# Decoder layer on eight cores: biases moved into the first row of centred weights, one turn of the maxima per tile, third normalisation on ScalarE

## The chip, the cores and the metric

One Trainium2 chip, eight cores. Each core runs the same program on an eighth of the batches (8 of 64) and holds all weights; nothing is exchanged between cores. The metric is device time in microseconds of the slowest core, the median of several runs. The engines of a core are TensorE (PE), VectorE (DVE), ScalarE (ACT), GpSimd (POOL) and SyncE (SP, which here only issues DMAs); 16 DMA engines serve the core.

## The reference

```python
x = x + attn(layernorm(x), w_qkv, b_qkv, w_fc, b_fc)       # 16 heads of depth 8, rope indexed by head, softmax
x = x + xattn(layernorm(x), ctx, ctx)                      # q * scan(r = 0.9 r + ctx*ctx)
x = x + ffn(layernorm(x), W1, b1, W2, b2, expert_W, expert_b)
# ffn: h = relu(x@W1+b1); e = argmax(softmax(h@W2+b2)); out = x@expert_W[e] + expert_b[e]
```

x is 64 x 64 x 128 and float32, so a core has 8 batches of 64 tokens. W1 is 128 x 64, W2 is 64 x 8, expert_W is 8 x 128 x 128. The layernorm has no gain and no shift: its output is (x - mean) / sqrt(var + eps), and the 128 values of a token sum to zero.

## The kernel before

A core's 512 tokens are four tiles of 128 tokens (two batches each), tokens in the 128 partitions. Each tile t goes through the same stages, and the four are interleaved by hand: every engine has one list of stage calls, `scores_a0(1)` and so on, written out in the order in which it runs them. An engine runs its list strictly in that order and stops at each call until the semaphores in it (`wait_ge`) are reached.

The stages of a tile: `stats1`, `mean1` (DVE), `widen1`, `root1` (POOL: variance + eps, then power -0.5), `norm1` (DVE for tile 0, POOL for the others), `xT_turn` (PE transpose, copied by ACT), `project_q`, `project_k`, `project_v` (PE), `hi`/`lo` (ACT and DVE split q and k in two float16 parts), `turn_q`/`turn_k` and their copies, `scores_a`/`scores_b` (heads in halves jj = 0 and 1) and `scores_T` (the transposed scores), `maximum(jj)` (DVE, L487), `mT_turn(jj)` (PE transpose of the maxima, L978) and `mT_copy(jj)` (ACT), `subtract(jj)` (PE), `exp(jj)` (ACT), `weigh(jj)` (PE), `invert`, `divide` (DVE), `attT_turn` and its copy, `project_out`, then `stats2` .. `gate`, `add2` (L514; its second factor `rstd` is made by `widen2`, `root2` on POOL) give `x2`. `stats3`, `mean3` (DVE), `widen3`, `root3` (POOL) and `norm3` (DVE, L519) lead to `x3T_turn`. `hidden`, `relu`, `logits`, then `route`, `candidates`, `foremost`, `one_hot` (DVE) make the mask of the chosen expert. `experts(n)` multiplies with two experts at a time (L1077). DVE masks experts 0 to 3, ACT masks experts 4 to 7 (`late_expert`, L770), and POOL (`fold4`, `fold2`, `fold1`) or PE (`sum_late`, L1085) adds them. The last output is stored by SP.

How biases come in before: as one more matmul into the same PSUM bank. `project` adds `one_row` x `b_sb` (L899, float32). The residual x is added by a matmul with the identity (L1022), the output bias as three bfloat16 rows (L1023), the expert biases likewise (`expert_bias`, L1066), and so the gate's b2 (L1045). b1 is the bias operand of `relu`. POOL prepares the three bfloat16 parts of each of these rows between its two groups of normalisation work (L189 to L297).

DMAs: SP issues 26 transfers and ACT one (`ident`). The weight transfers have 128 rows, one per partition; the large ones are `w_sb` (128 x 256 and 128 x 128), `C` (128 x 4 x 128) and `ew_sb` (128 x 8 x 128). `warm` (L862) keeps PE busy with matmuls on zeros, 28 of them ahead of the first real one.

Of the kernel before, what the change touches and what calls it, by code (L numbers as in the profile page):

```python
# [18 lines left out]
ALU = mybir.AluOpType  # L19
ACT = mybir.ActivationFunctionType  # L20
# [6 lines left out]
P = 128  # L27
# [31 lines left out]
def decoder_layer(nc, x, ctx_in, w_qkv, b_qkv, w_fc, b_fc, w1, b1, w2, b2, ew, eb, early, late_consts, lower, shift, out):  # L59
# [5 lines left out]
    with ExitStack() as stack:  # L65
# [6 lines left out]
        def sem(name):  # L72
# [53 lines left out]
        mx = sb("mx", [P, tiles, HALVES, 2 * QUADS])  # L126
        mT = sb("mT", [P, tiles, HALVES, P], F16)
# [6 lines left out]
        x2 = sb("x2", [P, tiles, P])  # L134
        xn3 = sb("xn3", [P, tiles, P])
# [6 lines left out]
        folded = sb("folded", [P, tiles, HALF_EXPERTS, P])  # L142
# [28 lines left out]

        def column(ap):
            return ap.rearrange("(n a) -> n a", a=1)


# [11 lines left out]
        def take(eng, src, above, c, rows):  # L187
            marks = lower_sb[0:rows, 2 * (rows > BPARTS) + c:2 * (rows > BPARTS) + c + 1]
            return eng.tensor_scalar(above[:, c, :], src, marks, None, ALU.mult)  # L189
# [4 lines left out]
        def _(sp):  # L194
            sp.dma_start(X[:, 0, :], x_t[0]).then_inc(x_in[0], 16)
            sp.dma_start(w_sb[:, 0:2 * P], w_qkv[:, 0:2 * P]).then_inc(w_in, 16)
            sp.wait_ge(S["pad_b"], 1)
            sp.dma_start(b_sb[0:BPARTS, :], row(b_qkv[0:2 * P]).to_broadcast([BPARTS, 2 * P])).then_inc(b_in, 16)
            sp.dma_start(X[:, 1, :], x_t[1]).then_inc(x_in[1], 16)
            sp.dma_start(lower_sb[:, :], lower).then_inc(lower_in, 16)  # L200
            sp.dma_start(w_sb[:, 2 * P:], w_qkv[:, 2 * P:]).then_inc(wv_in, 16)
            sp.dma_start(X[:, 2, :], x_t[2]).then_inc(x_in[2], 16)
            sp.wait_ge(S["pad_shift"], 1)
            sp.dma_start(shift_sb[0:2 * QUADS, :, :], shift).then_inc(shift_in, 16)
            sp.dma_start(X[:, 3, :], x_t[3]).then_inc(x_in[3], 16)
# [3 lines left out]
            sp.dma_start(bv_sb[:, :], column(b_qkv[2 * P:3 * P])).then_inc(fc_in, 16)  # L209
            sp.dma_start(b_fc_sb[:, :], row(b_fc).to_broadcast([BPARTS, P])).then_inc(fc_in, 16)  # L210
            for c in range(BPARTS):
                sp.dma_start(eb_sb[EXPERTS * c:EXPERTS * c + EXPERTS, :], eb).then_inc(eb_in, 16)
            sp.wait_ge(S["pad_ffn"], 3)
# [1071 lines left out]
```

## Time and profile before

| | us |
|---|---|
| median of 3 runs (lowest, highest) | 53.51 (53.45, 53.63) |
| the profiled execution, its own time | 53.62 |
| its span, first to last instruction, slowest core | 51.8 (cores 51.6 to 51.8) |
| PE busy | 45.6 (88%) |
| DVE busy | 32.2 (62%) |
| ACT busy | 25.0 (48%) |
| POOL busy | 26.5 (51%) |
| data moved by DMA | 1.88 MB, mean 36 GB/s |
| TensorE's granted clock | 1.000 on seven cores, 0.992 on one |

The span is the time between the first and the last instruction of one execution; the device time holds 1.8 us more around it. Busy shares are averages over stages that have different limits, so the views by stretch and by time are read beside them. A queue's share is the time its packets took, as a share of what 16 DMA engines have in the span.

### The profile page before, as it was taken

How to read it: one execution, taken by the hardware profiler on the slowest of the kernel's cores; microseconds unless marked ns; L12 is line 12 of the kernel's file. 1: busy time of each engine (PE TensorE's matmuls, PEld its weight loads, DVE VectorE, ACT ScalarE, POOL GpSimd, SP SyncE). 2: the span in 40 equal slices, each digit the busy share in tenths (PEclk: the TensorE clock that was granted, in tenths of full speed). 3: DMA queues.
4: the chain of work that ended last, by engine and by line, in shares of the span. 5: the costliest groups of instructions: out<-in, count | busy, mean ns of one | idle time of the engine just before them, and what ended most of it. 6: DMA issues, size and time to landing. Idle time of an engine off the chain costs nothing.

```text
span 51.8 us, 1809 instructions; the slowest of 8 cores (51.6 to 51.8 us)
## 1 busy us (share of the span) xinstructions
PE 45.6 (88%) x666; PEld 35.5 (69%) x666; DVE 32.2 (62%) x105; ACT 25.0 (48%) x76; POOL 26.5 (51%) x60
## 2 busy tenths in 40 slices
PE   1999979985999999999999999999899986978910
PEld 1777776652779897789985997867788824673900
DVE  3963567355050498358745779466966968878830
ACT  1820057600699446990799214750693082372500
POOL 5004279997999980613004050514039399979000
PEclk9999999999999999999999999999999999999999
DMA  0637494139300000000000000000000000100111
GB/s 0 137 59 157 117 167 107 13 78 230 102 9 0 0 13 0 0 0 13 0 0 0 25 0 0 0 6 13 0 0 0 0 0 0 51 0 0 51 51 51
DMA packets 4014, 1.88 MB, mean 36 GB/s; under 512 B 768, under 2 KB 4006, under 8 KB 4006
## 3 DMA queue, kind: packets, MB, share of 16 engines
q1 hardware_dynamic: 3862, 1.71, 14.5%
q8 instruction: 5, 0.08, 0.6%
q10 hardware_dynamic: 144, 0.07, 0.4%
q14 instruction: 3, 0.02, 0.2%
HBM read 1.51 MB, written 0.26 MB: 34 GB/s over the span
## 4 chain that ended last, share of the span: by engine, by line
PE 38%; DVE 20%; POOL 14%; issue 7%; DMA 7%; SPq 4%; ACT 4%; DVEq 1%; POOLq 0%
DMA X<-in_x_dram 7%; PE ps_c L1007 6%; POOL rstd L315 5%; POOL xn L321 4%; DVE x L514 3%; DVE mine L561 3%; PE ps_k L1077 3%; PE ps_e L988 3%; DVE mx L487 2%; PE ps_s L911 2%; PE ps_c L1085 2%; PE ps_d L873 2%; PE ps_s L929 2%; POOL kv L301 2%; PE ps_e L969 2%
## 5 line engine op out<-in xcount | busy, mean ns | idle before, releaser
L308 POOL TENSOR_TENSOR ve<-mv,eps_sb 128x1 f32<-128x1 f32 x12 | 2.3, 191 | 19.0 <-DVE mv L460 19.0
L862 PE MATMUL ps_d<-still 128*128 128x256 f16 x42 | 8.0, 345 | 1.2 <-DVE still L409 1.0
L315 POOL TENSOR_TENSOR rstd<-ve,half 128x1 f32<-128x1 f32 x12 | 6.8, 563 | 0.8 <-POOL ve L308 0.2
L862 PEld LDWEIGHTS ps_d<-still 128*128 128x128 f16 x42 | 5.0, 125 | 3.0 <-DVE still L409 1.0
L487 DVE TENSOR_REDUCE mx<-ps_s 128x8 f32<-128x512 f32 x8 | 5.1, 685 | 1.9 <-PE ps_s L929 1.9
L1007 PEld LDWEIGHTS ps_c<-V,ET 128*64 128x64 f32 x128 | 4.1, 137 | 1.1 <-issue 0.8
L739 ACT ACTIVATE ET<-ps_e 128x512 f32<-128x512 f32 x8 | 4.7, 612 | 0.2 <-PE ps_e L988 0.2
L1007 PE MATMUL ps_c<-V,ET 128*64 128x18 f32 x128 | 4.6, 213 | 0.0
L1077 PE MATMUL ps_s<-ew_sb,x3T 128*128 128x256 f32 x16 | 4.4, 388 | 0.0
L770 ACT ACTIVATE mine<-ps_s,mask 128x128 f32<-128x128 f32 x8 | 2.3, 370 | 3.4 <-DVE mask L543 3.4
L745 ACT COPY attT<-ps_c 128x128 f32<-128x128 f32 x4 | 1.1, 268 | 5.1 <-PE ps_c L1015 5.1
L929 PE MATMUL ps_s<-qkT 32*64 32x64 f16 x128 | 3.5, 195 | 0.0
L969 PE MATMUL ps_e<-qkT 32*64 32x64 f16 x128 | 3.3, 192 | 0.0
L476 DVE TENSOR_TENSOR parts<-ps_k,parts 128x256 f16<-128x256 f32 x4 | 1.7, 424 | 2.6 <-ACT parts L712 2.5
L770 ACT ACTIVATE mine<-ps_k,mask 128x128 f32<-128x128 f32 x8 | 2.8, 377 | 1.0 <-DVE mask L543 1.0
L514 DVE SCALAR_TENSOR_TENSOR x<-gated,rstd,x 128x128 f32<-128x128 f32 x4 | 2.3, 584 | 1.5 <-POOL rstd L315 1.5
L703 ACT COPY xT<-ps_q 128x128 f32<-128x128 f32 x4 | 1.1, 280 | 4.1 <-PE ps_q L886 4.1
L733 ACT ACTIVATE mT<-ps_s 8x128 f16<-8x128 f32 x8 | 1.9, 262 | 2.1 <-PE ps_s L978 2.0
L1077 PEld LDWEIGHTS ps_s<-ew_sb,x3T 128*128 128x128 f32 x16 | 2.7, 191 | 0.2
L969 PEld LDWEIGHTS ps_e<-qkT 32*64 32x64 f16 x128 | 2.8, 107 | 0.0
L495 DVE RECIPROCAL rec<-ps_c 128x16 f32<-128x16 f32 x4 | 1.0, 255 | 2.7 <-PE ps_c L1007 2.6
L929 PEld LDWEIGHTS ps_s<-qkT 32*64 32x64 f16 x128 | 2.4, 105 | 0.4 <-issue 0.2
(141 smaller groups left out, 119.9 us busy)
## 6 DMA issues: line engine op xcount, KB each, us to landing
ew_sb<-in_L_ffn_expert_W_dram SPq DMA_DIRECT2D x1, 512.0 KB, 5.5
X<-in_x_dram SPq DMA_DIRECT2D x4, 64.0 KB, 3.2
C<-in_ctx_dram SPq DMA_DIRECT2D x1, 256.0 KB, 4.0
out_dram<-O SPq DMA_DIRECT2D x4, 64.0 KB, 1.5
w_sb<-in_L_attn_w_qkv_dram SPq DMA_DIRECT2D x1, 128.0 KB, 3.5
late_sb<-in_late_dram SPq DMA_DIRECT2D x1, 68.0 KB, 3.7
ident<-in_early_dram ACTq DMA_DIRECT2D x1, 64.0 KB, 2.1
w_sb<-in_L_attn_w_qkv_dram SPq DMA_DIRECT2D x1, 64.0 KB, 2.6
```

Of the source, the lines that this page charges most:

```text
L308: g.tensor_tensor(ve[:, n - 1, t, :], mv[:, n - 1, t, 1:2], eps_sb[:, :], ALU.add).then_inc(S[f"ve{n}"], 1)
L315: g.tensor_tensor(rstd[:, n - 1, t, :], ve[:, n - 1, t, :], half[:, :], ALU.pow).then_inc(S[f"rstd{n}"], 1)
L321: g.tensor_scalar(xn1[:, t, :], X[:, t, :], mv[:, 0, t, 0:1], rstd[:, 0, t, :], ALU.subtract, ALU.mult).then_inc(S["xn1_pool"], 1)
L487: v.tensor_reduce(mx[:, t, jj, :], ps_s[jj][:, :].rearrange("p (h s) -> p h s", s=T), AX_X, ALU.max).then_inc(S[f"mx{jj}"], 1)
L514: v.scalar_tensor_tensor(out=x2[:, t, :], in0=gated[:, t, :], scalar=rstd[:, 1, t, :], in1=x1[:, t, :], op0=ALU.mult, op1=ALU.add).then_in ...
L739: sc.activation(ET[:, t, jj, :, :].rearrange("p g t -> p (g t)"), ps_e[jj][:, :], ACT.Exp, scale=SCALE).then_inc(S[f"exp{jj}"], 1)
L770: sc.activation(mine[:, t, e, :], ps_y[t][1][:, P * i:P * i + P], ACT.Copy, scale=mask[:, t, e:e + 1]).then_inc(S["late"], 1)
L862: mm(ps[:, 0:WARM_COLS], still[:, 0:P], still[:, :], start=True, stop=True)
L929: return mm(ps[tok, at:at + T], qkT[rows, t, 0, g, tok], qkT[rows, t, 1, g, tok], stop=False, skip_group_check=True, **how)
L969: last = mm(ps_e[jj][T * h2:T * h2 + T, at:at + T], qkT[rows, t, 1, g, tok], qkT[rows, t, 0, g, tok], start=(g == 0 and b == 0), stop=Fals ...
L1007: last = mm(ps_c[tok, VCOL * pair:VCOL * pair + VCOL], ET[:, t, jj, g, tok], V[:, t, b, VCOL * pair:VCOL * pair + VCOL], start=True, stop= ...
L1077: mm(ps_y[t][half][:, two], x3T[:, t, :], ew_sb[:, 2 * n:2 * n + 2, :].rearrange("p e n -> p (e n)"), start=False, stop=True, skip_group_c ...
```

## The change

1. **Biases.** With inputs that sum to zero over the 128 features, x . w is the sum over features 1 to 127 of x_k (w_k - w_0). So every weight matrix is centred on chip (each row less row 0), column 0 of the normalised tile is set to the constant 1 (`xn1`, `xn3`), and row 0 of the weights holds the bias. For that the raw rows 1 to 127 are loaded into one buffer, the bias into its row 0, and row 0 of the matrix is loaded into rows 1 to 127 of a second buffer by a broadcast (`w_raw`/`w_row`, `w1_raw`/`w1_row`, `ew_raw`/`ew_row`). A subtraction makes the weights: `center_qk` on DVE, `center_v`, `center_1` and `center_e(0..3)` on POOL. All bias matmuls of `project` and of the experts go, and the POOL chain that prepared their rows. b2 is a 65th row of `w2_sb`, fed by a hidden unit that is always 1.
2. **Residual.** `with_bias` (POOL) makes `Xb` = X + b_fc; `add1` (DVE) adds it to the projection and writes `x1`; the identity matmul, the row matmul and `x1_copy` (ACT) go. `stats2` then reads `x1`.
3. **Maxima.** Both halves' maxima are turned by one `mT_turn` and copied once; `subtract(jj)` uses a shift matrix for each half.
4. **Third normalisation** on ScalarE: `shift3` (POOL) makes -mean x rstd, `norm3` on ACT scales and shifts.
5. **Experts 0 to 3** of all tiles are added up by DVE's `select`; `fold4` and `product` go, and POOL stores tile 2 as well.
6. **Order.** The lists of all engines are written anew.

The core of the diff:

```diff
-            sp.dma_start(w_sb[:, 0:2 * P], w_qkv[:, 0:2 * P]).then_inc(w_in, 16)
+            sp.dma_start(w_raw[1:P, 0:2 * P], w_rest[:, 0:2 * P]).then_inc(w_in, 16)
+            sp.dma_start(w_raw[0:1, 0:2 * P], row(b_qkv[0:2 * P])).then_inc(w_in, 16)
...
-            sp.dma_start(ew_sb[:, :, :], ew.rearrange("e k n -> k e n")).then_inc(ew_in, 16)
+            sp.dma_start(ew_raw[1:P, :, :], e_rows[1:P]).then_inc(ew_in, 16)
+            sp.dma_start(ew_raw[0:1, :, :], eb.rearrange("(a e) n -> a e n", a=1)).then_inc(ew_in, 16)
+            sp.dma_start(ew_row[1:P, :, :], e_rows[0:1].to_broadcast([P - 1, EXPERTS, P])).then_inc(ew_in, 16)
...
+            act.dma_start(w_row[1:P, 0:2 * P], w_qkv[0:1, 0:2 * P].to_broadcast([P - 1, 2 * P])).then_inc(w_in, 16)
...
+            def center_e(n):
+                two = slice(2 * n, 2 * n + 2)
+                pool.wait_ge(ew_in, 48)
+                pool.wait_ge(S["row_e"], 1)
+                g.tensor_tensor(ew_sb[:, two, :], ew_raw[:, two, :], ew_row[:, two, :], ALU.subtract).then_inc(S["w_e"], 1)
...
+            def center_qk(_):
+                dve.wait_ge(w_in, 48)
+                dve.wait_ge(S["row_qkv"], 1)
+                v.tensor_tensor(w_sb[:, :], w_raw[:, 0:2 * P], w_row[:, 0:2 * P], ALU.subtract).then_inc(S["w_qk"], 1)
...
+            def add1(t):
+                dve.wait_ge(S["fc_ps"], t + 1)
+                dve.wait_ge(S["xb"], t + 1)
+                v.tensor_tensor(x1[:, t, :], ps_c[:, 2 * P:3 * P], Xb[:, t, :], ALU.add).then_inc(S["x1"], 1)
...
-                    mm(ps, xT[:, t, :], w_sb[:, cols], start=True, stop=False)
-                    last = mm(ps, one_row[:, :], b_sb[:, cols], start=False, stop=True)
-                    last.then_inc(S[name], 1)
+                    mm(ps, xT[:, t, :], w_sb[:, cols], start=True, stop=True).then_inc(S[name], 1)
...
-                mm(ps_c[:, 2 * P:3 * P], attT[:, t, :], wfc[:, :], start=True, stop=False)
-                mm(ps_c[:, 2 * P:3 * P], ident, X[:, t, :], start=False, stop=False)
-                mm(ps_c[:, 2 * P:3 * P], ones_rows[:, :], o_rows[:, :], start=False, stop=True).then_inc(S["fc_ps"], 1)
+                pe.wait_ge(fc_in, 32)
+                mm(ps_c[:, 2 * P:3 * P], attT[:, t, :], wfc[:, :], start=True, stop=True).then_inc(S["fc_ps"], 1)
```

What moves on POOL, between `square_ctx` (kv) and the second normalisation of tile 0 (the first `ve` that waits for `s_mv2`), before:

```order
L301 TENSOR_TENSOR kv<-C 128x512 [waits c_in]
L189 TENSOR_SCALAR o_above<-b_out,lower_sb 3x128 [waits lower_in,s_b_out]
L189 TENSOR_SCALAR eb_above<-eb_sb,lower_sb 24x128 [waits lower_in,eb_in]
...
L260 TENSOR_TENSOR eb_all<-eb_rows,lower_sb 24x1024 [waits s_pad_eb,s_eb_rows]
...
L279 TENSOR_TENSOR b_rows<-b_rest,b_above 3x8 [waits s_pad_rows,s_b2_above]
L308 TENSOR_TENSOR ve<-mv,eps_sb 128x1 [waits s_mv2,s_eps]
L315 TENSOR_TENSOR rstd<-ve,half 128x1 [waits s_ve2]
```

and now:

```order
L256 TENSOR_TENSOR kv<-C 128x512 [waits c_in]
...
L252 TENSOR_TENSOR Xb<-X,b_fc_all 128x128 [waits fc_in,x_in3]
L241 TENSOR_TENSOR w_sb<-w_raw,w_row 128x64 [waits s_pad_ffn,s_row_1,ffn_in]
L247 TENSOR_TENSOR ew_sb<-ew_raw,ew_row 128x256 [waits s_row_e,ew_in] x4
L263 TENSOR_TENSOR ve<-mv,eps_sb 128x1 [waits s_mv2,s_eps]
L270 TENSOR_TENSOR rstd<-ve,half 128x1 [waits s_ve2]
```

The small row work is replaced by work on 128 partitions, and four instructions that wait for the expert weights (`ew_in`) now stand ahead of `widen2(0)`.

What moves on SP, the transfers of the weights, before (24 and 3 and 8 rows are the small ones):

```order
L196 DMA w_sb<-in_L_attn_w_qkv_dram 128x256
L198 DMA b_sb<-in_L_attn_b_qkv_dram 3x256 [waits s_pad_b]
L199 DMA X<-in_x_dram 128x128
L200 DMA lower_sb<-in_lower_dram 24x12
L201 DMA w_sb<-in_L_attn_w_qkv_dram 128x128
...
L214 DMA w_sb<-in_L_ffn_W_dram 128x64 [waits s_pad_ffn]
...
L218 DMA ew_sb<-in_L_ffn_expert_W_dram 128x8x128
```

and now (ACT issues a `w_row` of 127 x 256 beside these):

```order
L183 DMA w_raw<-in_L_attn_w_qkv_dram 127x256
L184 DMA w_raw<-in_L_attn_b_qkv_dram 1x256
L185 DMA X<-in_x_dram 128x128
L186 DMA w_raw<-in_L_attn_w_qkv_dram 127x128
L187 DMA w_raw<-in_L_attn_b_qkv_dram 1x128
L188 DMA w_row<-in_L_attn_w_qkv_dram 127x128
...
L198 DMA w_raw<-in_L_ffn_W_dram 127x64
...
L200 DMA w_row<-in_L_ffn_W_dram 127x64
...
L204 DMA ew_raw<-in_L_ffn_expert_W_dram 127x8x128
L205 DMA ew_raw<-in_L_ffn_expert_b_dram 1x1024
L206 DMA ew_row<-in_L_ffn_expert_W_dram 127x8x128
```

Every weight matrix but `wfc` and `w2_sb` now comes as two transfers of 127 rows.

What moves on DVE at tile 0's first statistics, before:

```order
L454 BN_STATS st<-X 128x6 [waits x_in0]
L460 BN_AGGR mv<-st 128x2 [waits s_st1]
L465 TENSOR_SCALAR xn<-X,mv,rstd 128x128 [waits s_rstd1]
L454 BN_STATS st<-X 128x6 [waits x_in1]
L460 BN_AGGR mv<-st 128x2 [waits s_st1]
```

and now:

```order
L403 BN_STATS st<-X 128x6 [waits x_in0]
L380 TENSOR_TENSOR w_sb<-w_raw,w_row 128x256 [waits s_row_qkv,w_in]
L414 BN_AGGR mv<-st 128x2 [waits s_st1]
L403 BN_STATS st<-X 128x6 [waits x_in1]
L419 TENSOR_SCALAR xn<-X,mv,rstd 128x127 [waits s_rstd1]
```

`center_qk`, which waits for the weights of q and k, stands between the statistics and the mean of tile 0.

## Rows read from the trace of the kernel before

**Rows 1.** The page, part 3: queue, packets, MB, share of 16 engines' span

```profile
DMA packets 4014, 1.88 MB, mean 36 GB/s; under 512 B 768, under 2 KB 4006, under 8 KB 4006
q1 hardware_dynamic: 3862, 1.71, 14.5%
q10 hardware_dynamic: 144, 0.07, 0.4%
```

**Rows 2.** DMA view of 11 to 14.5 us, while the expert weights land

```profile
q1 hardware_dynamic: 1014, 0.51, 56.6%
```

**Rows 3.** DMA view of 43 to 52 us, the four output stores

```profile
q1 hardware_dynamic: 576, 0.26, 9.7%
out_dram<-O SPq DMA_DIRECT2D x4, 64.0 KB, 1.5
```

**Rows 4.** By stretch: us, busy of PE, PEld, DVE, ACT, POOL, granted clock, DMA share, GB/s

```profile
1.00:2.00 1.00, 0.96 (x5) 0.71 (x6) 0.97 (x6) 0.84 (x1) 0.34 (x2) 1.00 0.10 25
2.00:3.00 1.00, 1.00 (x7) 0.69 (x6) 0.91 (x4) 0.54 (x2) 0.00 (x0) 1.00 1.08 191
...
13.40:35.40 22.00, 21.86 (x467) 18.56 (x465) 13.02 (x38) 14.38 (x42) 10.07 (x24) 1.00 0.03 6
35.40:47.60 12.20, 10.82 (x62) 7.98 (x61) 9.88 (x33) 5.42 (x21) 8.21 (x15) 1.00 0.02 5
```

**Rows 5.** Chain that ended last, start and length: before kv, and at the end

```profile
11.21 1.02 POOL kv L301
...
12.27 1.13 PE ps_d L873 x2
13.39 0.22 PE ps_s L978 x2
...
13.84 0.22 PE ps_k L899 x2
...
19.76 0.22 PE ps_c L1022 x2
19.98 0.06 PE ps_c L1023
...
49.58 0.29 DVE O L574
```

**Rows 6.** Timeline of DVE: start, length, line, operation

```profile
3.87 0.29 DVE L454 BATCH_NORM_STATS2 st<-X 128x6 f32<-128x128 f32 x1
...
21.97 0.35 DVE L514 SCALAR_TENSOR_TENSOR x<-gated,rstd,x 128x128 f32<-128x128 f32 x1 [0.52 <-POOL rstd L315]
...
25.00 0.28 DVE L500 TENSOR_TENSOR att<-ps_c,rec 128x128 f32<-128x128 f32 x1
...
39.28 1.28 DVE L514 SCALAR_TENSOR_TENSOR x<-gated,rstd,x 128x128 f32<-128x128 f32 x1 [0.51 <-POOL rstd L315]
```

**Rows 7.** Timeline of PE

```profile
25.41 0.27 PE L1015 MATMUL ps_c<-ident,att 128*128 128x128 f32 x1
...
27.46 0.66 PE L911 MATMUL ps_s<-w_v,xT 128*64 128x128 f32 x8
28.05 0.39 PE L1066 MATMUL ps_k<-eb_all,ones_rows 128*128 128x512 bf16 x1
28.28 0.38 PE L1066 MATMUL ps_q<-eb_all,ones_rows 128*128 128x512 bf16 x1
...
34.26 1.11 PE L1007 MATMUL ps_c<-V,ET 128*64 128x18 f32 x32
```

**Rows 8.** Groups of instructions: count, busy us, mean ns of one, idle before

```profile
L315 POOL TENSOR_TENSOR rstd<-ve,half 128x1 f32<-128x1 f32 x12 | 6.8, 563 | 0.8 <-POOL ve L308 0.2
...
L337 POOL TENSOR_TENSOR folded<-mine 128x256 f32<-128x256 f32 x1 | 0.7, 722 | 0.2 <-ACT mine L770 0.2
```

**Rows 9.** Timeline of POOL, around the slow x2 of tile 3

```profile
39.16 1.26 POOL L328 TENSOR_TENSOR folded<-mine 128x512 f32<-128x512 f32 x1
```

More of the change, by code:

```diff
@@ new lines, in clear, with center_v @@
+                g.memset(ew_row[0:1, :, :], 0.0).then_inc(S["row_e"], 1)
+            def center_v(h2):
+                pool.wait_ge(wv_in, 48)
+                pool.wait_ge(S["row_qkv"], 1)
+                pool.wait_ge(S["pad_wv"], 1)
+                to, raw, first_row = (a.rearrange("p (g h d) -> p h g d", h=2, d=DEPTH)[:, h2]
+                                      for a in (w_v[:, h2, :], w_raw[:, 2 * P:], w_row[:, 2 * P:]))
+                g.tensor_tensor(to, raw, first_row, ALU.subtract).then_inc(S["w_v"], 1)
@@ L353, in _ @@
             root1(0)
+            center_v(0)
             widen1(1)
+            center_v(1)
             root1(1)
@@ L380, in _ @@
             root3(0)
+            shift3(0)
             widen2(1)
@@ L384, in _ @@
             root3(1)
+            shift3(1)
             widen2(2)
@@ L630, in _ @@
             mean3(1)
-            invert(2)
-            divide(2)
-            norm3(1)
-            max0(3)
-            max1(3)
+            add1(2)
+            route(0)
             stats2(2)
+            candidates(0)
             mean2(2)
+            foremost(0)
             gate(2)
-            add2(2)
-            stats3(2)
-            mean3(2)
+            one_hot(0)
             invert(3)
             divide(3)
-            route(0)
-            norm3(2)
-            candidates(0)
-            foremost(0)
-            one_hot(0)
-            product(0)
+            add2(2)
+            select0(0)
+            stats3(2)
+            select1(0)
+            mean3(2)
+            select2(0)
+            add1(3)
+            select3(0)
             stats2(3)
@@ L676, in _ @@
             select2(3)
-            add3(2)
             select3(3)
@@ L1053, in bank_free @@
                 elif t == 1:
-                    pe.wait_ge(S[f"mT{half}"], tiles)
+                    pe.wait_ge(S["mx1" if half else "mT"], tiles)
                 elif half:
@@ new lines, in _ @@
+            turn_k(2)
+            scores_T0(1)
+            subtract1(1)
+            subtract0(1)
+            project_out(0)
+            xT_turn(3)
+            scores_a1(2)
+            scores_a0(2)
+            idle(ps_d, "rs", 1, 1)
+            scores_b1(2)
+            scores_b0(2)
+            scores_T1(2)
+            project_q(3)
+            project_k(3)
+            weigh0(1)
+            weigh1(1)
+            project_v(3)
+            mT_turn(2)
+            turn_q(3)
+            turn_k(3)
```

603 lines of the change are left out of this document (243 added, 360 removed).

## Prediction

> **What bounds the kernel now.** Read the stretches first [rows 4]: from 13.4 to 35.4 us PE is busy for 21.86 of 22.00 us, so work taken from PE there shortens the run. Before that the chain runs over POOL to kv (11.21 to 12.23 us) and the decay matmul behind it [rows 5]; after it over short steps of DVE, ACT and PE to O's end at 49.58 + 0.29 = 49.87 us [rows 5]. DMA plays no part in this: its share is 0.03 from 13.4 us on [rows 4]. That is what to look at in this change, since it alters the shape of nearly every weight transfer.
>
> **How many DMA engines a transfer gets.** ACT's queue has one transfer, `ident` with 128 rows, and 144 packets [rows 1]: 128 of data and 16 more, one for each engine that took part. SP's queue has 3862 packets [rows 1]. Its data packets follow from the code, one per row and contiguous piece: X and the stores 1024 together, `w_sb` for q and k 128 and for v 128, C 512, late 128, `wfc` 128, bv 128, w1 128, b1 and w2 64 each, `ew_sb` 1024, and 3 + 24 + 8 + 3 + 24 + 3 = 65 for the transfers of few rows; in all 3521. So 3862 - 3521 = 341 are the additional ones. Eighteen transfers have 64 or 128 rows: 18 x 16 = 288. The other 53 belong to the eight transfers with 3, 24, 8, 3, 8, 8, 8 and 3 rows. With one engine per row up to 16 they would have 57, with always 16 they would have 128; 3 + 12 + 8 + 3 + 8 + 8 + 8 + 3 = 53 fits only if 24 rows run on 12 engines, the largest number up to 16 that divides the rows. For 127, a prime, that number is 1. The Trainium skill, "DMA: Bandwidth & Descriptors", section "Why a DMA increments its semaphore by 16 and not by 1", states this rule and names 127 partitions as a case that gets one engine. By that rule the trace's count of 53 agrees; no transfer of before has so many rows on so few engines.
>
> So I take it that each of the eight 127-row transfers runs on a single engine, and that all eight share the same one; the second half no row shows, and rival B prices the other case. The same section states that a transfer takes the lowest-numbered engines, by which they would share one.
>
> **Part 1, the transfers (on the path).** Bytes: per row 1024 (q, k) + 512 (v) + 256 (w1) + 4096 (experts) = 5888, twice (raw and row), x 127 = 1.50 MB, or 2921 packets of 512 B. Price of a packet on its engine: while the expert weights land, 56.6% of 16 engines for 3.5 us over 1014 packets is 31.3 ns [rows 2]; in the stores 9.7% x 16 x 9 us over 576 packets is 24.3 ns, or 27.3 ns if the 64 small ones among them cost nothing [rows 3]. The first is with all engines loading, the second with little traffic, which is nearer to one lone engine: I take 27.3, ends 24.3 and 31.3. 2921 x 27.3 = 79.7 us (71.0 to 91.4). Data begins at about 2.0 us [rows 4]. That engine also carries a sixteenth of the 128-row loads ahead (772 KB / 16 = 97 packets, 2.6 us). From the last packet to the semaphore at most the 1.5 us of a store's whole landing [rows 3]; I take 1.0. Expert weights complete at 2.0 + 79.7 + 2.6 + 1.0 = **85.3 us** (75 to 98), instead of 5.5 us after an issue at 9.9.
>
> Earlier points on the way: the q and k weights are 508 packets' worth, so `center_qk` can start at about 2.0 + 13.9 + 1 = 17 us, where tile 0's mean now stands behind it on DVE (its statistics were at 3.87 [rows 6]); the v weights land 7 us later. All that delays tile 0 by some 17 us, and is hidden by the wait for the experts.
>
> **Who waits.** On POOL `center_e(0..3)` stand ahead of `widen2(0)` and `root2(0)`. DVE's list then stops at `add2(0)`, which needs that `rstd`, and with `divide(1)` behind it; PE stops at `attT_turn(1)`, ACT at its copy. What is done by then: attention of tiles 0 and 1 up to `weigh`, tile 2's and 3's projections and turns, `x1` of tile 0. From tile 0's statistics to its `add2` the trace has 3.87 to 21.97, 18 us [rows 6]; from the v weights at 24 us that is 42 us. From there to 85 us all four engines idle.
>
> **After the weights.** Four POOL subtractions of 128 x 256 at 0.72 [rows 8] (nearest row: an add of that shape) = 2.9 us; widen 0.19 and gap 0.1, root 0.56 [rows 8], 0.85 together; `add2` 0.35 [rows 6] and `divide(1)` 0.28 [rows 6] = 0.63. So `attT_turn(1)` is at 85.3 + 4.4 = 89.7 us. Before it stood at 25.41 [rows 7], and O ended at 49.87: 24.46 us. Of this is already done: turns of q and k of tile 3 (0.45) and `project_v(3)` (0.60 [rows 7]). Taken from PE up to `weigh1(3)` (34.26 + 1.11 = 35.4 [rows 7]): two out-projections' identity and row matmuls 2 x 0.28 [rows 5], two of the maxima turns at 0.11 [rows 5], four expert biases at 0.22 [rows 7] = 1.7. Moved behind `weigh(3)`: two expert matmul pairs, 0.87; added: logits(0) and three idle matmuls, 0.6. Sum -3.0, so 21.5. The end stage I leave as it was: `add1` costs 0.29 (as O's add [rows 5]) for 0.28 of matmuls saved; `shift3` adds some 0.2 to each tile, four `select` instead of one `product` 0.7 on DVE for tiles 0 and 1, against a shorter collision: x2 of tile 3 took 1.28 instead of 0.35 us [rows 6] because `fold4`, 1.26 us, had begun just before it [rows 9], and `fold2`, which takes its place, is 0.72 [rows 8]. O ends at 89.7 + 21.5 = 111.2. The last store and the end add 51.8 - 49.87 = 1.9, and what lies around the span 53.62 - 51.8 = 1.8: **114.9 us**.
>
> **Clock.** The granted clock is 1.00 in every stretch [rows 4], with PE never idle for more than a microsecond. Now PE idles for over 40 us. No row prices that: it may cost nothing, or PE's work behind the wait, some 18 us of it busy, may run longer, at most twice as long. I take 2 us, since most of the rest is latency of other engines: **117**. The Trainium skill, "TensorE: Matmul & The Clock Gate", Part 1, states that an idle array falls from 2.4 to 1.2 GHz and comes back after sustained work. No run here shows it so far; by it the 2 us would be spent in scores and weighing of tiles 2 and 3.
>
> The sum is made against the profiled execution (53.62); the median of before is 0.1 lower.
>
> **Parts 2 to 6** (residual, maxima, ScalarE's norm, selects) are in the sum above; what they save on PE counts only behind the wait.
>
> **Rivals.**
> - *A: the 127 rows are spread over 16 engines.* Then the loads end at about 18 us (twice the bytes of the 2.4 us in which experts landed) and nothing waits for them. The sum: start +1.1 (DVE waits for the weights ahead of tile 0's mean, and two `center_v` stand among POOL's normalisations, which lead to kv); PE in the middle: 6 bias matmul pairs x 0.22, 3 x 0.28, 4 turns x 0.11, 4 expert biases x 0.22 [rows 5, 7], less five idle matmuls 0.5 = 2.9, and tile 1's projections (0.45) move into the wait for kv: -3.4; end -0.4. That gives 53.6 - 2.7 = 50.9, faster. It decides at one question: whether the count 53 says what I read in it. Chance 9%.
> - *B: single engines, but different ones, or one that is quicker when alone.* The experts' two transfers side by side, 1016 x 27.3 ns = 27.7 us from about 11 us on, would land at 39 and give 71; a lone engine at half the packet price gives some 77 to 97. The lowest price in any row is `ident`'s, 0.4% x 16 x 51.8 us / 144 = 23 ns [rows 1]. Chance 6%.
> - *C: one engine, and PE keeps half clock for the rest*: up to 18 us more than 115, and with the upper packet price (+12): above 134. Chance 4%.
> - *D: gains and losses of A cancel*: within 0.3%. 1%.
>
> **Numbers.** The forecast, one engine at 24 to 31 ns a packet and the clock short, has 80%: 98 to 134 us, predicted 117. Faster 9%, within 0.3% (about what a measurement of this kernel can tell from no change) 1%, slower 90%. The range leaves out A, B and the far part of C.
>
> **What would show it.** A DMA share near 1/16 = 0.06 from about 5 us on to 83 us, at about 18 GB/s; `ew_row` landing over 70 us after its issue; `center_qk` at 15 to 17 us; the first `center_e` at 75 to 98; one idle time of DVE and PE of 40 us or more put down to POOL's rstd and behind it the DMA; then some 25 us from `center_e` to O. It is wrong if the expert weights land before 30 us, if `widen2(0)` does not wait for `center_e`, or if the rest behind the wait takes clearly more than 26 us, which would be the clock's or my walk's fault.

## The result, and the profile after

The changed kernel takes 115.06 us (median of 4 runs, 114.44 to 115.85) against 53.48 us before (median of 4, 53.45 to 53.63): 2.151 times as long (95% interval 2.135 to 2.168). The profiled execution took 115.52 us; its slowest core has a span of 113.7 us, the others 109.5 to 112.0. Times are medians over all runs of a kernel; a ratio with an interval leaves out runs in a slower state that some executions show. The forecast was 117 us, range 98 to 134.

The page of the kernel after, slowest core, parts 2 and 3 (slices of 2.8 us), beside [rows 1]:

```profile
PE   6930000539999994000000000000059999999791
POOL 6000002059920000000000000001940233247650
PEclk9997555555559999855555555555555555559999
DMA  1000000361100100000000000000000000000001
...
q1 hardware_dynamic: 4908, 2.38, 7.7%
q10 hardware_dynamic: 272, 0.20, 0.6%
```

All engines stand still from 44 to 79 us, and before that from about 8 to 18 us. ScalarE's queue (q10) had 144 packets for `ident` [rows 1]; now 272, that is 127 of data and one additional: one DMA engine. The two halves of the q and k weights are issued on two queues, `w_raw` by SP and `w_row` by ACT. The DMA view of 8 to 14 us, with both under way (and then the v weights), has these rows:

```profile
DMA packets 140, 0.13 MB, mean 22 GB/s; under 512 B 3, under 2 KB 140, under 8 KB 140
...
q10 hardware_dynamic: 70, 0.07, 3.6%
q1 hardware_dynamic: 70, 0.06, 3.2%
```

The two queues take turns, packet for packet, and together they have 6.8% of 16 engines and 22 GB/s, what one engine alone has later on: they share one engine. While the expert weights load, the DMA view of 50 to 78 us has this row, to be held against the 56.6% of [rows 2]:

```profile
q1 hardware_dynamic: 1186, 0.61, 7.2%
```

1186 packets in 28 us are 23.6 ns for one, one behind the other; 0.61 MB in that time are again 22 GB/s.

Waits of the kernel after (engine, line, waited for: us in total, times, longest):

```profile
POOL ew_sb L247 <- DMA ew_row<-in_L_ffn_expert_W_dram: 47.2, 1, 47.2
...
DVE x L468 <- POOL rstd L270: 39.6, 1, 39.6
PE ps_c L943 <- DVE att L454: 39.5, 1, 39.5
...
DVE w_sb L380 <- DMA w_raw<-in_L_attn_b_qkv_dram: 15.4, 1, 15.4
```

Read upwards: DVE stands at `center_qk` (L380) for 15.4 us; later PE waits for DVE's `divide(1)`, DVE for POOL's root, POOL for the DMA. The timelines of the same core (start, length, line, operation) give the order, the last two rows beside the `add2` and `attT_turn(1)` of [rows 6, 7]:

```profile
18.53 0.43 DVE L380 TENSOR_TENSOR w_sb<-w_raw,w_row 128x256 f32<-128x256 f32 x1 [15.44 <-DMA w_raw<-in_L_attn_b_qkv_dram]
...
79.27 2.77 POOL L247 TENSOR_TENSOR ew_sb<-ew_raw,ew_row 128x256 f32<-128x256 f32 x4 [47.24 <-DMA ew_row<-in_L_ffn_expert_W_dram]
82.00 0.19 POOL L263 TENSOR_TENSOR ve<-mv,eps_sb 128x1 f32<-128x1 f32 x1
82.27 0.56 POOL L270 TENSOR_TENSOR rstd<-ve,half 128x1 f32<-128x1 f32 x1
...
82.93 0.35 DVE L468 SCALAR_TENSOR_TENSOR x<-gated,rstd,x 128x128 f32<-128x128 f32 x1 [39.58 <-POOL rstd L270]
...
83.54 0.47 PE L943 MATMUL ps_c<-ident,att 128*128 128x128 f32 x1 [39.54 <-DVE att L454]
```

From the expert weights to `attT_turn(1)` are 4.3 us, and from there to the end of O (111.44 + 0.29, against 49.58 + 0.29 in [rows 5]) 28.2 us. By stretch (columns as in [rows 4]):

```profile
10.00:30.00 20.00, 6.98 (x94) 5.38 (x95) 3.75 (x14) 2.23 (x6) 6.74 (x14) 0.50 0.20 48
...
50.00:100.00 50.00, 16.34 (x187) 13.27 (x187) 7.70 (x31) 5.07 (x15) 8.14 (x19) 0.50 0.04 13
...
84.00:96.00 12.00, 11.89 (x175) 10.15 (x176) 4.68 (x19) 4.27 (x11) 3.65 (x10) 0.50 0.01 3
100.00:105.00 5.00, 4.88 (x23) 4.36 (x24) 3.38 (x15) 2.79 (x11) 3.22 (x7) 0.80 0.04 13
105.00:113.70 8.70, 5.48 (x34) 3.99 (x32) 5.34 (x19) 3.53 (x13) 3.56 (x8) 1.00 0.09 26
```

The granted clock is at its half level from 50 to 100 us, though PE has been busy again since 83.5; from 84 to 96 us, the row of that stretch, PE is busy for 11.89 of 12 us. In 100 to 105 us it is 0.80, so it was at half for 2 us more, some 18 us of renewed work in all. Before the change it was 1.00 in every stretch [rows 4].

One view was not expected. SyncE's own queue (start, length of the issue):

```profile
5.65 8.96 SPq L187 DMA_DIRECT2D w_raw<-in_L_attn_b_qkv_dram  x1
...
28.54 0.26 SPq L204 DMA_DIRECT2D ew_raw<-in_L_ffn_expert_W_dram  x1
28.84 23.34 SPq L205 DMA_DIRECT2D ew_raw<-in_L_ffn_expert_b_dram  x1
52.22 0.26 SPq L206 DMA_DIRECT2D ew_row<-in_L_ffn_expert_W_dram  x1
```

An issue that follows a transfer of 127 rows can take long: 8.96 and 23.34 us here, 1.67 to 5.16 us behind the others, instead of about 0.4. So these loads also hold up everything behind them on the queue: X of tile 2 is issued at 14.95 us, C at 21.33. The last of these issues shows once more that the engine is the same: `ew_row` is on the queue from 52.48 us on, while `ew_raw` runs until 54.8 (the one packet of 4 KB behind it, the expert biases, stands in the DMA view of 54.5 to 55.5 us), and from 52.4 to 53.4 us there are 42 packets, the one engine's number, and not twice that.

### The profile page after: what moved, and what is told of

Its sections match the earlier page's. It is cut to its first block, busy times and chain, and to the rows that moved or that the text cites. A ratio compares the mean times of both kernels' runs of the same rounds, so it can differ in the third digit from the quotient of the medians.

```text
span 113.7 us, 1720 instructions; the slowest of 8 cores (109.5 to 113.7 us)
## 1 busy us (share of the span) xinstructions
PE 53.4 (47%) x624; PEld 41.6 (37%) x624; DVE 29.6 (26%) x107; ACT 24.5 (22%) x69; POOL 25.4 (22%) x63
## 3 DMA queue, kind: packets, MB, share of 16 engines
q1 hardware_dynamic: 4908, 2.38, 7.7%
## 4 chain that ended last, share of the span: by engine, by line
issue 49%; PE 19%; DMA 15%; POOL 9%; DVE 3%; ACT 1%; SPq 1%; POOLq 0%; DVEq 0%
DMA w_raw<-in_L_attn_b_qkv_dram 15%; PE ps_c L935 3%; POOL rstd L270 2%; PE ps_s L993 2%; PE ps_q L993 2%; POOL ew_sb L247 2%; PE ps_e L917 2%; PE ps_k L993 2%; PE ps_c L948 1%; PE ps_d L965 1%; PE ps_e L899 1%; POOL Xb L252 1%; PE ps_c L1001 1%; POOL ve L263 1%; POOL kv L256 1%
## 5 line engine op out<-in xcount | busy, mean ns | idle before, releaser
L943 PE MATMUL ps_c<-ident,att 128*128 128x128 f32 x4 | 1.6, 397 | 39.5 <-DVE att L454 39.5
L943 PEld LDWEIGHTS ps_c<-ident,att 128*128 128x128 f32 x4 | 0.8, 194 | 39.9 <-DVE att L454 39.7
L247 POOL TENSOR_TENSOR ew_sb<-ew_raw,ew_row 128x256 f32<-128x256 f32 x4 | 2.8, 724 | 47.2 <-DMA ew_row<-in_L_ffn_expert_W_dram 47.2
L799 PE MATMUL ps_d<-still 128*128 128x256 f16 x43 | 9.5, 380 | 1.0 <-DVE still L360 1.0
L820 PE MATMUL ps_q<-ident,xn 128*128 128x128 f32 x4 | 1.5, 367 | 13.8 <-DVE xn L419 13.8
L935 PE MATMUL ps_c<-V,ET 128*64 128x18 f32 x128 | 6.0, 243 | 0.0
L935 PEld LDWEIGHTS ps_c<-V,ET 128*64 128x64 f32 x128 | 5.6, 181 | 1.0 <-issue 0.7
L380 DVE TENSOR_TENSOR w_sb<-w_raw,w_row 128x256 f32<-128x256 f32 x1 | 0.4, 426 | 15.4 <-DMA w_raw<-in_L_attn_b_qkv_dram 15.4
L899 PE MATMUL ps_e<-qkT 32*64 32x64 f16 x128 | 4.3, 220 | 0.0
L841 PE MATMUL ps_s<-w_v,xT 128*64 128x128 f32 x32 | 3.2, 328 | 2.1 <-POOL w_v L235 2.1
L993 PE MATMUL ps_q<-ew_sb,x3T 128*128 128x256 f32 x8 | 3.7, 554 | 0.0
```

The lines of the kernel that those rows point to most:

```text
L247: g.tensor_tensor(ew_sb[:, two, :], ew_raw[:, two, :], ew_row[:, two, :], ALU.subtract).then_inc(S["w_e"], 1)
L799: mm(ps[:, 0:WARM_COLS], still[:, 0:P], still[:, :], start=True, stop=True)
L841: last = mm(ps_s[1][T * h2:T * h2 + T, at:at + P], xT[:, t, T * b:T * b + T], w_v[:, h2, :], start=True, stop=True)
L899: last = mm(ps_e[jj][T * h2:T * h2 + T, at:at + T], qkT[rows, t, 1, g, tok], qkT[rows, t, 0, g, tok], start=(g == 0 and b == 0), stop=Fals ...
L935: last = mm(ps_c[tok, VCOL * pair:VCOL * pair + VCOL], ET[:, t, jj, g, tok], V[:, t, b, VCOL * pair:VCOL * pair + VCOL], start=True, stop= ...
L943: nc.tensor.transpose(ps_c[:, 3 * P:4 * P], att[:, t, :], ident).then_inc(S["attT_ps"], 1)
```

## Experiments

Twelve kernels ran, each beside fresh runs of the kernel before (53.5 to 53.7 us median). T stands for the theory of the prediction: 127 rows run on one DMA engine, all these transfers run on the same one, and POOL's `center_e` passes the wait on to all engines. `PIECES` is `[(1, 16), (16, 128)]` wherever it stands.

### Which transfers, and how many engines

**e1_split**: every transfer of 127 rows cut in two.

```diff
-            sp.dma_start(ew_raw[1:P, :, :], e_rows[1:P]).then_inc(ew_in, 16)
+            for a, z in PIECES:
+                sp.dma_start(ew_raw[a:z, :, :], e_rows[a:z]).then_inc(ew_in, 16)
...
-                pool.wait_ge(ew_in, 48)
+                pool.wait_ge(ew_in, 80)
```

> The kernel after with every transfer of 127 rows cut in two, rows 1 to 15 and rows 16 to 127; nothing else changes but the counts that are waited for. Theory T (a transfer runs on as many DMA engines as the largest number up to 16 that divides its rows, so 127 rows run on one): 15 and 112 rows run on 15 and 16 engines, the expert weights land before 20 us, nobody waits for them, and the time is rival A's of the prediction, 50.9 us (49.5 to 53). Rival R1 (the new orders and waits are the cost: center_e ahead of the second normalisation on POOL, center_qk ahead of the mean on DVE): the bytes and the orders are the same, so the long wait of POOL stays and the time is above 100 us. Rival R2 (the doubled bytes of the weights are the cost, whatever their shape): likewise above 100 us.

Measured: 57.5 us (53.74 to 59.71, 8 runs). The page of the quickest run and two of its cores:

```profile
q1 hardware_dynamic: 5118, 2.38, 20.3%
q10 hardware_dynamic: 302, 0.20, 4.2%
...
core 3: 51.9 us, clock 0.934
core 4: 49.0 us, clock 1.000
```

The same bytes, orders and waits in half the time: R1 and R2 fall. The experts land later than expected, at 21.2 to 22.6 us on the eight cores of that run, and POOL waits 3.9 to 6.9 us for them, but PE's waits don't grow by it. Of the 64 core spans in the eight runs the least is 49.0 and the median 50.6 us (before: 51.6), so a core that keeps its clock is at rival A's 50.9 less the 1.8 around the span. But the time is that of the slowest core, and in seven of the eight runs one to four are at 53 to 58 us. That part of the expectation missed; the fourth group below is about it.

**e2_experts_split** and **e3_experts_127**: the cut for the experts alone, and for all but the experts.

> Only the two expert transfers are cut in rows 1 to 15 and 16 to 127; those of q, k, v and W1 keep 127 rows. Theory T: the start is as in the kernel after (center_qk at 18.5 us, center_v at 23.9), since 762 packets of 512 B lie ahead on the one engine; then nothing waits for the experts, and the time is rival A's 50.9 plus the lag of tile 0, some 17 us: 68 (65 to 74). If the one engine costs only through the experts: near 51. Rival R1: above 100.

> The counterpart: all transfers are cut but the two of the experts, which keep 127 rows. Theory T: the start is quick, the experts' 2032 packets begin at about 8 us and take 24.8 ns each on one engine, 50.4 us, so center_e starts at about 60; behind it the kernel after needed 4.3 us to attT_turn(1) and 28.2 to the end of O, 3.8 follow: 60 + 36 = 96 (92 to 101). If q, k and v had queued on another engine than the experts, the saving against after would be none: 115.

Measured: e2 75.8 us (74.94 to 77.41, 3 runs), e3 96.04 us (one run). Centring of the experts in both, on the slowest core:

```profile
39.82 2.76 POOL L250 TENSOR_TENSOR ew_sb<-ew_raw,ew_row 128x256 f32<-128x256 f32 x4 [7.67 <-DMA ew_row<-in_L_ffn_expert_W_dram]
```

```profile
63.13 2.77 POOL L253 TENSOR_TENSOR ew_sb<-ew_raw,ew_row 128x256 f32<-128x256 f32 x4 [46.05 <-DMA ew_row<-in_L_ffn_expert_W_dram]
```

and the issue of the experts' first transfer in e3, to be held against the 28.54 of after:

```profile
11.61 0.25 SPq L210 DMA_DIRECT2D ew_raw<-in_L_ffn_expert_W_dram  x1
```

e3: the time was as expected, by two errors that cancel: the experts landed 3 us later than expected, and the rest took 29.1 us instead of 32.5 (the clock was back at full from about 77 us on, after some 10 us of renewed work). Against after the experts land 16 us earlier (63.1 for 79.3). But they are also issued 16.9 us earlier (11.61 for 28.54), since the loads of q, k, v and W1, cut in two, no longer hold up SyncE's queue, and that alone gives the saving. The expectation that different engines would save nothing didn't reckon with this, so e3 doesn't tell whether the experts share an engine with q, k and v. That the loads share one is shown in after itself, by the two queues' rows of 8 to 14 us and by `ew_row`, which brings no second stream beside `ew_raw`. e2: `center_qk` at 18.7 us and `center_v` at 24.0 as expected, but the time is 7.8 us above the 68 and outside the range. The expectation took the experts to be early; they are issued behind SyncE's held-up queue, POOL still waits 7.7 us for them, and on the slowest core the granted clock is 0.53 over 10 to 30 us and 0.66 over 40 to 60. So T holds for the part of each (the start's lag stays, the long wait for the experts goes), and the queue's hold-up is a cost of its own.

**e6_divisors**: as e3, with the experts' rows cut so that their numbers have other divisors.

```diff
-            sp.dma_start(ew_raw[1:P, :, :], e_rows[1:P]).then_inc(ew_in, 16)
+            for a, z in [(1, 9), (9, 128)]:
+                sp.dma_start(ew_raw[a:z, :, :], e_rows[a:z]).then_inc(ew_in, 16)
...
-            sp.dma_start(ew_row[1:P, :, :], e_rows[0:1].to_broadcast([P - 1, EXPERTS, P])).then_inc(ew_in, 16)
+            for a, z in [(1, 5), (5, 128)]:
+                sp.dma_start(ew_row[a:z, :, :], e_rows[0:1].to_broadcast([z - a, EXPERTS, P])).then_inc(ew_in, 16)
```

> As e3_experts_127, but the experts' rows are cut otherwise: ew_raw in rows 1 to 8 (8 rows) and 9 to 127 (119 = 7 x 17 rows), ew_row in rows 1 to 4 (4 rows) and 5 to 127 (123 = 3 x 41 rows). By the largest divisor up to 16 they get 8, 7, 4 and 3 engines. The 952 packets of 119 rows then take 136 x 24.8 ns = 3.4 us, the 984 of 123 rows 328 x 24.8 ns = 8.1 us; if they share engines with what lies ahead, the experts are complete at about 25 us (issue at 13 to 15) and nothing waits long: time 54 to 60, with the start's clock as in e1. If the rule were otherwise and any odd number of rows runs on one engine: about 96, as e3. If the number were always 16 but for primes: as e1, with the experts at 21 us. The additional packets of the queue tell the number of engines: 8 + 7 + 4 + 3 = 22 for these four, against 15 + 16 + 15 + 16 = 62 in e1, so 5118 - 40 = 5078 packets.

Measured: 63.1 us (one run), and the page's count:

```profile
q1 hardware_dynamic: 5078, 2.38, 17.2%
```

5078 to the packet, that is 8 + 7 + 4 + 3 engines for 8, 119, 4 and 123 rows. The other kernels fit as well: after has seven transfers of one engine where e1 has pairs of 15 and 16, and 5118 - 7 x 30 = 4908; e2 has 4968, e3 5058. The experts are complete at 25.7 to 27.6 us, as by the 8.1 us for 123 rows on three engines. The time missed its 54 to 60: POOL waits 8.6 to 11.1 us for the experts, on the slowest core PE then waits 3.3 us at `attT_turn(1)`, and the clock is at half behind it for a second time. The Trainium skill, "DMA: Bandwidth & Descriptors", section "Why a DMA increments its semaphore by 16 and not by 1", gives the largest divisor up to 16; these four transfers agree, and so do all 127-row ones. That the engines taken are the lowest-numbered is stated in that section of the Trainium skill too; the runs show only that the transfers of 127 rows share one.

### Who passes the wait on

**e5_center_late**: the centring of the experts moved on POOL, the transfers left alone.

```diff
-            center_e(0)
-            center_e(1)
-            center_e(2)
-            center_e(3)
             widen2(0)
...
             root2(2)
+            center_e(0)
+            center_e(1)
+            center_e(2)
+            center_e(3)
             widen3(2)
```

> The kernel after with center_e(0) to (3) moved on POOL from ahead of widen2(0) to behind root2(2); the transfers stay on one engine. The prediction's step that these four instructions hold up all four engines from add2(0) on: then the second normalisation of tiles 0 to 2 and the scores and weighing of tiles 2 and 3 run before 60 us, beside the load, and only the experts and tile 3's rest come after 79.3 us: 2.8 for center_e, then some 15 to 18 us to the end (the last stretch of before, from 35.4 to 49.9 us, with x2 of tile 3 still to make): 100 to 104 instead of 115. If they wait for the experts in another way too (PE's list), 115.

Measured: 101.97 us (one run). The waits and the timeline:

```profile
PE ps_q L993 <- POOL ew_sb L247: 29.7, 1, 29.7
...
POOL ew_sb L247 <- DMA ew_row<-in_L_ffn_expert_W_dram: 26.8, 1, 26.8
```

```profile
78.94 2.77 POOL L247 TENSOR_TENSOR ew_sb<-ew_raw,ew_row 128x256 f32<-128x256 f32 x4 [26.81 <-DMA ew_row<-in_L_ffn_expert_W_dram]
...
97.92 0.29 DVE L520 TENSOR_TENSOR O<-ps_c,mine 128x128 f32<-128x128 f32 x1 [0.21 <-PE ps_c L1001]
```

The experts land as late as in after, PE's long stop is now at `experts0(0)`, and 13 us of work have moved beside the load. The step on POOL's order is confirmed, and by its size (100 to 104 expected).

### What the clock costs

**e4_warm**, then **e9_bridge**: PE kept busy with zeros during its wait of 39.5 us.

```diff
             turn_k(3)
+            warm(ps_d, 345)
+            idle(ps_d, "w_e", 1, 32)
             attT_turn(1)
```

(e9; e4 has `warm(ps_d, 340)` alone.)

> The kernel after, with 340 more matmuls on zeros ahead of attT_turn(1), where PE waits for 39.5 us; at 0.107 us each they take 36 us and end before the wait does. The work behind the wait is the same. If the clock that had fallen to half is what made this part 28.2 us long instead of 21.5: that part goes back to about 22, and the time to 109 (107 to 111). If the clock costs nothing and the walk was short of work: 115, within 1.

> e4_warm with the bridge carried through: 345 matmuls on zeros ahead of attT_turn(1), then a wait for the first centred experts and 32 more (3.4 us). In e4 PE was again without work for 2.8 to 4.0 us while POOL centred the experts, and the clock was at 0.50 from about 84 to 92 us or longer on every core; so e4 didn't hold what its expectation needed. If the clock is what lengthens the part behind the wait: it takes 22 us instead of 28.2, and the time is 109 (107 to 110.5). If not: 114 to 115.

Measured: e4 114.05 us (111.09 to 116.2, 4 runs), inconclusive, since PE's second gap let the clock fall again. e9 110.06 us (109.71 to 110.2, 4 runs), 2.053 times before (2.045 to 2.061). PE and DVE in e9, slowest core:

```profile
44.05 41.32 PE L799 MATMUL ps_d<-still 128*128 128x256 f16 x377
85.21 0.27 PE L943 MATMUL ps_c<-ident,att 128*128 128x128 f32 x1
...
106.02 0.29 DVE L520 TENSOR_TENSOR O<-ps_c,mine 128x128 f32<-128x128 f32 x1 [0.21 <-PE ps_c L1001]
```

The part behind the wait takes 106.31 - 85.21 = 21.1 us at full clock, against 28.2 in after. Not all of these 7.1 us need be the clock's: PE comes 1.7 us later than in after, at the end of the zeros, while `center_e` began 0.6 us earlier (78.67), so what POOL and DVE do meanwhile is done when PE starts. O ends 5.4 us earlier than in after (106.31 for 111.73), or 4.8 without those 0.6. So the half clock costs between 4.8 and 7.1 us; the time fell by 5.0. The Trainium skill, "TensorE: Matmul & The Clock Gate", Part 1, states that an idle array falls to 1.2 GHz; the granted clock of 0.50 in 50 to 78 us, where PE did nothing, agrees. The same part of the Trainium skill states that sustained work brings the clock back; here it was back after some 18 us of work in after and some 10 in e3.

### Can the split version be made faster than before?

**e7_warm_start** is e1 with `WARM_START` 40 instead of 26. **e8_start** is e1 with the loads of v on ScalarE's queue and a start in another order:

```diff
             stats1(0)
-            center_qk(0)
             mean1(0)
-            stats1(1)
             norm1(0)
+            center_qk(0)
+            stats1(1)
...
             xT_turn(0)
+            warm(ps_d, 8)
             project_q(0)
             project_k(0)
+            warm(ps_d, 4)
             project_v(0)
```

> e1_split with 40 instead of 26 matmuls on zeros ahead of the first transpose. In e1 they end at 6.1 us, and the transpose waits for the weights of q and k by way of center_qk: it starts at 7.4 us on a core that keeps its clock (span 49.0 us) and at 8.8 on the slowest, whose clock is at 0.50 from about 9 to 14 us. Theory T2 (the clock falls because PE has nothing to do in this gap, and this is what keeps e1 from 50.9 us): 14 more at 0.107 us fill to about 7.8, the clock holds on most cores, and the time falls from 57.5 to about 52.5 (51 to 55); the cores that were at 49.0 lose 0.5. Rival: the doubled loads, whose share of the DMA engines is 0.7 to 1.0 at that time, slow the cores by themselves, and the clock only follows: 57, within 1.

> e1_split with a better start: the loads of the v weights issued on ScalarE's queue instead of SyncE's (so X of tiles 1 to 3 is issued 2.7 us earlier), tile 0's mean and normalisation ahead of center_qk on DVE, the statistics of tile 1 ahead of center_v on POOL, and 8 matmuls on zeros behind the first transpose and 4 ahead of project_v, so that PE has no gap above about 0.6 us. Theory T2: the first transpose moves from 7.4 to about 6.4 us, the clock holds, span 48 to 49, time 50 to 51.5: below before. Rival (DMA share is the limit): above 53.

Measured: e7 54.85 us (52.67 to 60.09, 6 runs), within its range; 32 of its 48 core spans have a clock of 0.99 or more, against 15 of 64 in e1, and the median core is at 50.5. So the gap at the start did cost clock, though the times of e1 and e7 overlap and two of e7's runs are at 59 and 60. e8 59.34 us (57.29 to 67.0): missed, although its first transpose is earlier. In the profiled run the fastest core has a span of 48.6, and the slowest has this:

```profile
17.46 0.37 PE L908 MATMUL ps_e<-qkT 32*64 32x64 f16 x12
21.23 0.24 PE L908 MATMUL ps_e<-qkT 32*64 32x64 f16 x3 [3.39 <-issue]
```

PE stops in the middle of the 16 matmuls of one stage, for nothing that the profile names ("issue"), and the clock is at 0.70 in 20 to 24 us and 0.50 in the 4 us after. Such a stop can't be a semaphore of the program, since all 16 stand behind one set of waits. The DMA view has one 16 KB packet of instructions on the slowest core at 18 to 20 us, on the fastest at 14 to 16 us.

**e10_late_experts**: e8 with the expert weights later and POOL's order changed.

```diff
+            sp.wait_ge(S["mT"], 1)
             for a, z in PIECES:
                 sp.dma_start(ew_raw[a:z, :, :], e_rows[a:z]).then_inc(ew_in, 16)
...
+            sp.wait_ge(S["exp1"], 1)
             for a, z in PIECES:
                 sp.dma_start(ew_row[a:z, :, :], e_rows[0:1].to_broadcast([z - a, EXPERTS, P])).then_inc(ew_in, 16)
```

> e8_start with the two expert transfers issued late (the raw rows behind the first mT copy, the repeated row behind the first exp of tile 0, some 15 and 18 us), center_e moved on POOL to behind root2(0) and behind shift3(0), where POOL waits for DVE anyway, and kv made ahead of tile 3's normalisation. Theory T3: what made e8 slow (59.3 us, its slowest core waits 3.4 us at the second scores_T with no releaser in the profile, and its packet of instructions of 16 KB lies at 18 to 20 us instead of 14 to 16) is that the loading of PE's instructions queues behind the expert weights on the DMA engines, and after such a gap the clock is at half. With the expert weights later this packet lies ahead of them: no wait without a releaser above 0.5 us, span 47.5 to 49, time 50 (49 to 52). Rival (the instructions come late whatever is loaded, or the next packet is hit by the later weights): spread as in e8, above 54.

Measured: 62.7 us (60.14 to 63.65, 6 runs): the rival's second form. The first packet of instructions now comes at 12 to 16 us on all cores, ahead of the weights; but the next one meets them. PE's timeline of the slowest core:

```profile
23.62 0.19 PE L910 MATMUL ps_e<-qkT 32*64 32x64 f16 x1
28.24 0.53 PE L910 MATMUL ps_e<-qkT 32*64 32x64 f16 x13 [4.43 <-issue]
```

All eight cores have such a stop, of 0.7 to 5.0 us. T3's remedy fails; for its mechanism e12 has the evidence.

**e11_own_row** (on e7) and **e12_own_row_start** (on e8, with e10's order on POOL and early weights): the experts' row 0 is loaded once and spread inside the core.

```diff
+            sp.dma_start(ew_top[:, :].rearrange("a (e n) -> a e n", e=EXPERTS), e_rows[0:1]).then_inc(top_in, 16)
...
-                sp.dma_start(ew_row[a:z, :, :], e_rows[0:1].to_broadcast([z - a, EXPERTS, P])).then_inc(ew_in, 16)
+                sp.dma_start(ew_row[a:z, :, :].rearrange("p e n -> p (e n)"), ew_top[0:1, :].unsqueeze(1).to_broadcast([1, z - a, EXPERTS * P])).then_inc(ew_in, 16)
```

> e7_warm_start with the repeated row of the experts copied inside the core: row 0 of the eight expert matrices (4 KB) is loaded once, and from there it is sent to rows 1 to 127 of ew_row, instead of being read 127 times from the chip's memory by every core. In e7 and e1 the last 600 or so packets of the loads (from 18 to 22 us) move at some 160 in a microsecond and have a price of about 40 ns (36.1% of 16 engines for 2 us over 318 packets, 36 ns; 50.9% over 336, 48 ns) against 27.3 before. Theory T4 (all cores reading the same 4 KB is what makes this tail long, and it holds up the packet of PE's instructions): the experts are complete at about 18 us instead of 21 to 22, packets from the core's own memory are of 4 KB, and the spread between cores and the cases above 55 us go: 52 (51 to 53.5). Rival (a copy inside the core reads one partition only and is as slow or slower): experts after 22 us and 55 or more.

> The same copy of the row on e8_start, with the orders on POOL of e10_late_experts (kv ahead of tile 3's normalisation, center_e where POOL waits for DVE) but the expert weights issued as early as in e8. If the slow tail of the loads is what met the packet of instructions at 16 to 21 us in e8 (59.3 us) and it is gone: the fastest cores' span of 48.6 us less up to 1 us for kv on most cores, 50.5 (49 to 52.5). If the wait with no releaser stays at 2 to 5 us on one core or other: 56 to 61, as e8 and e10.

Measured: e11 73.31 us (72.8 to 74.44), 1.360 times before (1.350 to 1.369); e12 70.82 us (70.19 to 71.63), 1.315 times (1.309 to 1.322). e11's rival holds; e12 has the stop of its rival, but about three times as long as the 2 to 5 us named. Whether reading the same row from all cores makes e1's tail long stays open, since the copy that replaced it is slower by itself. e12, slowest core, by the DMA view of 18 to 30 us, that of 30 to 34 us, and PE's timeline:

```profile
q1 hardware_dynamic: 80, 0.33, 93.9%
```

```profile
q1 hardware_dynamic: 22, 0.02, 7.7%
q8 instruction: 1, 0.02, 1.5%
```

```profile
19.70 0.35 PE L911 MATMUL ps_e<-qkT 32*64 32x64 f16 x11
34.52 0.31 PE L911 MATMUL ps_e<-qkT 32*64 32x64 f16 x3 [14.47 <-issue]
```

The spread moves 0.33 MB in 12 us, 27 GB/s, with all 16 engines taken (93.9% x 16 x 12 / 80 = 2.3 us for a packet of 4 KB). No instructions come in these 12 us; they come when the load is over, and PE goes on at 34.52, 14.5 us after it stopped. e11 has the same stop, 12.4 us. The same order holds on every core of e8, e10 and e12 that stops for more than 1 us in the middle of this stage, 17 in all: PE goes on 1.0 to 1.6 us after a 16 KB packet of instructions has landed. And in after, while such a packet was under way (from 30.26 us on, for 0.96), the DMA view of 30.3 to 30.75 us has not one packet starting, where the engine of the expert weights otherwise starts 42 in a microsecond. So "issue" in e8 and e10 was PE waiting for its instructions, and they come through the same DMA engines as the weights. The Trainium skill, "Runtime: NRT & Kernel Launch", section "Instruction fetch mechanics", says that the sequencer fetches blocks of 16 KiB by a DMA queue of its own and that the cost is mostly hidden; size and queue agree with q8's row, but hidden it was not here: 14.5 us.

## Why the prediction was right, and where its terms were off

1. **Engines of a transfer** (one for 127 rows, from the count 53): right; q10's 272 packets and e6's 5078 show the divisor.
2. **All on the same engine** (assumed, no row): right; in after the two halves of the q and k weights, issued on two queues, share 22 GB/s and are complete only at 18.5 us, and `ew_row` adds nothing to that rate while `ew_raw` is still under way. The prediction had no term for SyncE's held-up issues.
3. **Price of a packet**, 27.3 ns: mis-sized. Undisturbed it was 23.6 ns, a little under the lower end of 24.3 and at the 23 of `ident`, which the prediction used only in rival B. `center_e` began at 79.3 us instead of 85.3. With 23.6 the prediction's own sum would be 2.0 + 68.9 + 2.6 + 1.0 = 74.5; of the other 4.8 some 3 lie ahead of the experts: by that sum their data would begin at 2.0 + 889 x 23.6 ns + 2.6 = 25.6 us, but they are issued at 28.54. How much of this is the held-up queue and how much dearer packets before it (q, k and v: 762 packets' worth by 23.9 us) the runs don't separate. The remaining 1.8 lie behind the experts' issue.
4. **The way through POOL** (centring, widen, root, `add2`, `divide`): 4.4 predicted, 4.3 measured, every duration within 0.13 us; `center_qk` at 18.5 instead of 17. e5 shows that it was POOL's order, and not the experts' own use, that cost 13 us.
5. **The rest at full clock**, 21.5 predicted: e9 has 21.1, or up to 23.4 (28.2 - 4.8) if what was done ahead of PE's start is counted in.
6. **Clock**, 2 us: mis-sized, it was 4.8 to 7.1. The step "most of the rest is latency of other engines" failed: PE was busy for 11.89 of the 12 us from 84 to 96, at half clock.
7. **Sum**: -6.0 from step 3 and +4.7 from 5 and 6 (28.2 for 23.5) cancel in large part; that 117 came as near to 115.1 as it did is in part luck.

Rival A's sum, 50.9 us, described one core well (e1: 49.0 + 1.8) and the kernel badly, since it had no term for cores that differ. How much of the remaining spread is the clock and how much the loading of instructions was not separated; on most slow cores of e8 and e10 both are there (the clock below 0.97 and a stop of 0.7 us or more).

## What to carry to other kernels

Count the rows of a transfer before its bytes: 127 rows run on one DMA engine, 112 and 15 on 16 and 15, and the packet count of a queue in a trace shows it. A load that looks harmless also holds up the issues behind it, PE's next instructions and, by the idle time, PE's clock, so a version with twice the weight traffic must be judged by its slowest core: in e1 and e7 the median core was 1 us faster than before, and the kernel 4.0 and 1.3 us slower. No version tried here beats the kernel before in its median; of all runs only one, of e7, was below it (52.67 us). Not tried: to load all 128 rows, which before ran on 16 engines, and to write the bias over row 0 afterwards.

## What was not expected of the hardware

- Issuing a DMA behind a one-engine transfer of 508 KB blocked SyncE's queue for 23.34 us, behind 64 KB for 8.96 us (with the q and k loads still ahead of it).
- PE stopped in the middle of a stage for 14.5 us, waiting for a 16 KB packet of instructions behind 4 KB packets of a copy inside the core.
- A copy that spreads one partition's 4 KB to 127 others ran at 27 GB/s with all engines taken; in e1, where it is read 127 times from the chip's memory, both expert loads were complete some 9 us after the first was issued (12.5 to about 22 us).
- The clock stayed at half for some 18 us of renewed work in after (83.5 to about 102 us). In e1's profiled run the slowest core has a gap of 2.7 us ahead of PE's first transpose and a clock of 0.50 from 9 to 15 us; a core with a gap of 1.0 us kept 1.00.
